# Sort stage of a graph network: pair-wise layout of the slot one-hot, and one half of a product handed to GpSimd

### Which function is being tuned?

```python
h = x @ W_in + b_in
for w1, b1, w2, b2, m1, c1, m2, c2 in layers:          # 4
    m = concatenate([h[row], h[col]], axis=1)          # row = src, col = dst
    m = silu(m @ w1 + b1)
    m = silu(m @ w2 + b2)
    agg = segment_sum(m, row, num_segments=N)
    z = silu(concatenate([h, agg], axis=1) @ m1 + c1)
    h = h + z @ m2 + c2
out = layernorm(x + h @ W_out + b_out)
```

### What was edited?

`iota_m` is kept for 2 tiles instead of 30, and `picks` is laid out as [15 pairs, 144 slots, 2 tiles] instead of [144 slots, 30 tiles]. Consecutive slots of one tile are thus 2 elements (4 bytes) apart instead of 30 (60 bytes). The comparison that makes it has as many elements as before, with an innermost run of 2. The receiver's half of `osd` (1,500 elements in each partition) is made by GpSimd instead of VectorE, with the semaphore `osd_d_set`; VectorE waits on it ahead of overwriting the oldest `oh`. The layout of `osd` stays.

```diff
-            iota_m = sb("iota_m", [P, CS, TG], BF16, early)
+            iota_m = sb("iota_m", [P, CS, 2], BF16, early)
...
-                picks = sb("picks", [P, 2, CS, TG], BF16, work)
+                picks = sb("picks", [P, 2, TG // 2, CS, 2], BF16, work)
...
@@ GpSimd
+            pool.wait_ge(bucket_set, 1)
+            for q in range(NQ):
+                pool.wait_ge(oh_set, q + 1)
+                if q >= 2:
+                    pool.wait_ge(put, q - 1)
+                G.tensor_tensor(osd[:, q % 2, 64:64 + NB, :], oh[:, q % (LEAD + 1), 0:NB, :],
+                                bc(sd[:, 1, tiles_of(q)], [P, NB, TG], 1), ALU.mult).then_inc(osd_d_set, 1)
...
@@ VectorE
+            v.sem_inc(bucket_set, 1)
...
-                halves = osd[:, s, :, :]
-                for w in range(2):
-                    V.tensor_tensor(halves[:, 64 * w:64 * w + NB, :], oh[:, q % (LEAD + 1), 0:NB, :],
-                                    bc(sd[:, w, at], [P, NB, TG], 1), ALU.mult).then_inc(osd_set, 1)
+                V.tensor_tensor(osd[:, s, 0:NB, :], oh[:, q % (LEAD + 1), 0:NB, :],
+                                bc(sd[:, 0, at], [P, NB, TG], 1), ALU.mult).then_inc(osd_set, 1)
...
                 if q + LEAD < NQ:
+                    v.wait_ge(osd_d_set, q)
                     one_hot(q + LEAD)
...
-                V.tensor_tensor(picks[:, s, :, :], iota_m[:, :, :], bc(idx[:, at], [P, CS, TG], 1),
+                V.tensor_tensor(picks[:, s, :, :, :], bc(iota_m[:, :, :], [P, TG // 2, CS, 2], 1),
+                                bc(idx[:, at].rearrange("p (k u) -> p k u", u=2), [P, TG // 2, CS, 2], 2),
                                 ALU.is_equal).then_inc(picks_set, 1)
...
@@ TensorE, place(q)
-                pe.wait_ge(osd_set, 2 * (q + 1))
+                pe.wait_ge(osd_set, q + 1)
+                pe.wait_ge(osd_d_set, q + 1)
...
-                    last = mm(put_ps[0:ROWS, s, :], osd[:, s, :, t], picks[:, s, :, t], start=t == 0, stop=t == TG - 1)
+                    last = mm(put_ps[0:ROWS, s, :], osd[:, s, :, t], picks[:, s, t // 2, :, t % 2], start=t == 0, stop=t == TG - 1)
```

More of the change, by code:

```diff
@@ L64, in build_gnn @@
     LEAD = BG + 2
-    assert L % 2 == 0 and NBA % NSG == 0 and 1 < ETAIL <= P and N % P and NB <= 64 and BG <= 32
+    assert L % 2 == 0 and NBA % NSG == 0 and 1 < ETAIL <= P and N % P and NB <= 64 and BG <= 32 and TG % 2 == 0
     MEAN = max(E - N, 0) / (NB * NQ)
@@ L284, in build_gnn @@
         turn = sem("turn")
+        bucket_set, osd_d_set = sem("bucket_set"), sem("osd_d_set")
         seq, base_set = sem("seq"), sem("base_set")
@@ L467, in _ @@
                                           (iota_i[:, :, :], [[1, VB * IB], [0, TG]], 0, 0),
-                                          (iota_m[:, :, :], [[1, CS], [0, TG]], 1, 0)):
+                                          (iota_m[:, :, :], [[1, CS], [0, 2]], 1, 0)):
                 G.iota(to, pattern, base=b0, channel_multiplier=mult,
```

### What did one profiled run look like?

The page is one execution under the profiler, slowest core; times in us unless marked ns, Lnnn a source line. Parts: engine busy times, 40 slices in busy tenths (PEclk is TensorE's granted clock), DMA queues, the critical chain, the costliest instruction groups (busy, mean ns, idle before and its releaser), DMA issues.

```text
span 4707.8 us, 153280 instructions
## 1 busy us (share of the span) xinstructions
PE 4122.5 (88%) x61934; PEld 3261.7 (69%) x61934; DVE 3602.5 (77%) x6196; ACT 1883.5 (40%) x3570; POOL 387.1 (8%) x518
## 2 busy tenths in 40 slices
PE   4799993299999994999999949999999499999994
PEld 4344441288888872888888728888887288888872
DVE  3666667299999972899999728999998289999983
ACT  1000000155555532555555325555554255555540
POOL 1000000100000001000000011000000110000000
PEclk8555555599999996999999969999999699999996
DMA  2000000245455532445555324455553154555531
GB/s 57 1 0 0 1 0 8 69 153 153 152 153 152 152 89 61 148 152 153 152 152 153 94 50 150 152 152 152 152 153 104 44 149 153 152 153 152 153 100 28
DMA packets 408933, 512.61 MB, mean 109 GB/s; under 512 B 141933, under 2 KB 199310, under 8 KB 408718
## 3 DMA queue, kind: packets, MB, share of 16 engines
q1 hardware_dynamic: 396917, 501.52, 36.4%
q0 software_dynamic: 7040, 7.10, 1.1%
q10 hardware_dynamic: 4860, 2.48, 0.2%
HBM read 493.12 MB, written 17.82 MB: 109 GB/s over the span
## 4 chain that ended last, share of the span: by engine, by line
PE 82%; issue 11%; DVE 3%; POOL 1%; DMA 1%; ACTq 1%; ACT 0%; POOLq 0%; DVEq 0%; SPq 0%
PE psum L1051 82%; ACTq L932 1%; POOL tab_a L514 1%; POOL tab_b L519 1%; DMA aggT<-in_x_dram 0%; DVE oh L634 0%; DMA gath<-dst_table,g_idx 0%; DMA spill_g<-dst_table,spill_at 0%; DVE a_i L661 0%; DMA records<-rec,pos_i 0%; DVE osd L666 0%; DVE recv L711 0%; POOL gath L498 0%; ACT xT L951 0%; DVE spill_d L704 0%
## 5 line engine op out<-in xcount | busy, mean ns | idle before, releaser
L1016 ACT ACTIVATE msg<-psum 128x512 f32<-128x512 f32 (+1 forms) x1000 | 554.4, 554 | 1078.6 <-PE psum L1051 1078.6
L1051 PE MATMUL psum<-pick,rows 125*64 125x512 bf16 (+1 forms) x6000 | 779.6, 368 | 217.8 <-ACT rows L997 217.8
L1051 PE MATMUL psum<-w_sb,s 128*128 128x128 f32 x7208 | 969.1, 275 | 1.2 <-ACT s L1033 1.2
L1051 PEld LDWEIGHTS psum<-w_sb,s 128*128 128x128 f32 x7208 | 948.5, 192 | 22.3 <-ACT s L1033 1.6
L1051 PEld LDWEIGHTS psum<-pick,tab_b 128*64 128x64 bf16 x36000 | 840.6, 113 | 164.8 <-issue 1.2
L1051 PE MATMUL psum<-pick,tab_b 128*64 128x80 bf16 (+5 forms) x36000 | 859.0, 199 | 0.0
L1051 PE MATMUL psum<-msg,pick_t 128*128 128x192 bf16 x7200 | 815.9, 254 | 12.0 <-DVE msg L854 12.0
L849 DVE TENSOR_TENSOR msg_r<-msg 128x512 f32<-128x512 f32 (+1 forms) x1000 | 635.9, 636 | 208.8 <-ACT msg L1020 201.9
L824 DVE TENSOR_SCALAR pick<-ids_bc,part 128x2048 bf16<-128x2048 bf16 (+1 forms) x1000 | 700.0, 700 | 45.3 <-DMA ids_bc<-dst_rows_d 41.0
L1006 ACT ACTIVATE s<-psum 128x512 f32<-128x512 f32 (+1 forms) x1000 | 557.8, 558 | 322.8 <-PE psum L1051 322.3
L1051 PEld LDWEIGHTS psum<-msg,pick_t 128*128 128x128 bf16 x7200 | 636.9, 147 | 51.2 <-issue 13.3
(11 more groups left out here) (227 smaller groups left out, 2479.5 us busy)
## 6 DMA issues: line engine op xcount, KB each, us to landing
ids_bc<-src_rows_d SPq DMA_DIRECT2D x800, 256.0 KB, 3.1
ids_bc<-dst_rows_d SPq DMA_DIRECT2D x800, 256.0 KB, 3.6
ids_bc<-src_rows_d SPq DMA_DIRECT2D x200, 128.0 KB, 2.7
ids_bc<-dst_rows_d SPq DMA_DIRECT2D x200, 128.0 KB, 3.0
msg<-dst_table SPq DMA_DIRECT2D x216, 32.0 KB, 1.7
src_table<-pick SPq DMA_DIRECT2D x40, 156.2 KB
dst_table<-pick SPq DMA_DIRECT2D x40, 156.2 KB
spill_g<-dst_table,spill_at POOLq DMA_INDIRECT x200, 3.3
```

The costliest lines, as they stand in the source:

```text
L1016: A.activation(msg[:, s, 0:tiles, :].rearrange("p t e -> p (t e)"), z_ps[:, s, 0:tiles * EH], ACT.Silu).then_inc(msg_set, 1)
L1051: return nc.tensor.matmul(o, a, b, start=start, stop=stop)
```

### How long did it take before?

| | |
|---|---|
| time, median of 3 | 4715.37 us |
| profiled execution | 4709.57 us, its span 4707.8 us |
| busy share of the span | PE 88%, PEld 69%, DVE 77%, ACT 40%, POOL 8% |
| placing matmuls | 1620, 414.2 us busy |
| their weight loads | 1620, 232.1 us busy |
| TensorE clock granted, in 40 slices | 8555555599999996999999969999999699999996 |

### What was expected?

TensorE bounds the sort's 54 rounds at 10.63 us each; afterwards VectorE and GpSimd holding each other up make 9.3 us, 1.3 less: 54 x 1.3 = 70 us off, so 4645 us, range 4550 to 4730.

### Did it help?

The edit saved 2.7% of the run time.

| | median of 4 | lowest to highest |
|---|---|---|
| before | 4716.44 us | 4711.45 to 4718.81 |
| after | 4591.46 us | 4582.51 to 4592.89 |

The ratio is 0.9732, with a 95% interval of 0.9716 to 0.9749. The median fell by 125 us; 4645 us was forecast, with a range of 4550 to 4730.

The account below looks back on a forecast made before the run.

Parts of the forecast that it names:

- TensorE set the pace, and the 60-byte step made its matmuls slow: Sort's 54 rounds: TensorE busy 94.8 of 100 us; placing matmuls take 253 ns each, put down partly to the 60-byte step.
- 135 ns: Placing matmul of 144 columns at half clock, scaled by columns from 90 ns; placing then takes about 4.1 us.
- The comparison keeps its 2.41 us in spite of innermost runs of 2: VectorE's comparison in each sort round, assumed to stay at 2.41 us, so VectorE's round comes to 6.4 us.
- The case for a slower kernel: Comparison takes twice 2.41 us and GpSimd's product still blocks VectorE: round about 11.8 us, time 4780 us; slower 0.17.
- GpSimd's product: "up to 3.8 us": GpSimd's 1,500-element product in each round, up to 3.8 us going by 967 ns for 384 elements.
- The two engines hold each other up: VectorE and GpSimd both read two operands from SBUF and block each other, so a round takes 9.3 us.
- VectorE's own 6.4: VectorE's round in the sort: 7.25 us less one product of about 0.9, if the comparison stays at 2.41 us.
- bounds of 8.4 and 10: Round: VectorE's two-operand work, about 4.6 us, plus 3.8 makes 8.4; up to 10 if none hides under VectorE's reduction.
- VectorE's round with both products at 7.25 us: VectorE's work in a sort round before the change: 68.2% of 10.63 us, 7.25 us.

### Why was the prediction right in direction and range, and where its sum missed?

The main cause of the 125 us is one thing: the 30 placing matmuls of a round read their moving operand with a step of 4 bytes instead of 60, and pass in 120 ns each instead of 253 at the same granted clock of 1.2 GHz. At this clock a round of TensorE shrinks from 10.6 us to 6.7, and VectorE, with 7.2 us of its own work, sets the pace instead. With that layout alone, and both products left on VectorE, the kernel took 4529.3 us, 184 less than before. The product on GpSimd alone gave 4714.0 us, no change, and on top of the layout it costs 62 us.

- **TensorE set the pace, and the 60-byte step made its matmuls slow.** Right. The prediction put the 253 ns down to the step, from a message round whose contiguous 192 columns pass in 90 ns at full clock, and expected 135 ns. Measured are 120, which is 144 columns at 1.2 GHz; 30 take 3.6 us instead of 7.6. (The 90 ns were 10 more than 192 columns at 2.4 GHz, and the scaling to 135 carried this over.) With a step of 20 bytes they took 267 ns and the kernel 4735.8 us. The Trainium skill, page "Advanced Engine Details and Errata", section SBUF Cachelines, says that SBUF has lines of 16 bytes and wants at least two accesses in one for full speed. By that, steps of 20 and 60 bytes are alike and one of 4 is free; the three measured durations agree, but for the 14 ns by which 20 bytes are slower. No step between 4 and 20 bytes was run, so no run shows where the cost begins.
- **The comparison keeps its 2.41 us in spite of innermost runs of 2.** Right: 2408 ns with the layout alone. The case for a slower kernel, double that, didn't come.
- **GpSimd's product: "up to 3.8 us", estimated from an operation on other types.** It was too long: unhindered it takes 2.8 us, and 3.7 on average in the changed kernel, where it waits for VectorE itself. This is the term that was mis-sized: with 2.8 in place of 3.8 the same sum gives a round of 8.3 us instead of 9.3.
- **The two engines hold each other up.** The mechanism was right, the term of the sum was not. The prediction took 9.3 us for a round, 2.9 above VectorE's own 6.4, a value chosen between bounds of 8.4 and 10. In the changed kernel VectorE was busy for 471.2 us of the sort, against 409.8 with the layout alone, which has one product more for each round (48.1 us). So it was held for 471.2 - (409.8 - 48.1) = 109.5 us, 2.0 for each of 54 rounds, and 6.4 + 2.0 makes 8.4. That is 0.9 us less in a round than forecast, some 48 us in all, and makes up most of the 55 us by which the forecast fell short of the gain (70 against 125). The mean distance of VectorE's reductions, all extras between rounds included, went from 10.98 us (the first starts at 148.4 us and the last of 54 at 730.3) to 8.68 (153.2 to 613.2), 2.3 less where 1.3 was expected.
- **What it didn't draw from its own numbers.** It had VectorE's round with both products at 7.25 us and with the held-up product at 9.3, and so had the answer that the second part of the change is a loss: 0.9 us of work is taken off VectorE for 2.0 us of holding. It summed both parts as one. That the loss is real and of this kind is shown by 4529.3 us without GpSimd's product, and by 4484.1 us where GpSimd only wrote (receivers left out) and VectorE was spared the product all the same. Nor is the hold the same everywhere: with the old layout, where VectorE had long waits for TensorE, it was 15.6 us over the sort in place of 109.5.
- **The reason for the hold.** The Trainium skill, page "SBUF — State Buffer", section Who interferes with whom, says that a VectorE instruction with two SBUF inputs contends with a GpSimd instruction that reads SBUF, not with one that only writes, and that the loser blocks fully. The traces agree for operations with two inputs: one of 0.18 us lasted 2.80 us, until 0.04 us after the product's end; with GpSimd filling instead of multiplying, VectorE's product was back at 931 ns from 1141. One-operand operations were blocked as well: the 30-element shift took 848 ns on average instead of 174, and where it lasted 2.76 us it too ended 0.04 us after GpSimd's product. What makes these wait was not tried by itself.

The granted clock rose from 0.50 to 0.77, which the prediction didn't foresee, but that is not the main cause. At the half clock TensorE needs 3.6 us for placing and 3.1 for count and rank, 6.7 together, which is less than VectorE's 7.16 in the kernel with the layout alone. It isn't worth nothing either: where count and rank ran at the half clock, VectorE's reduction waited up to 0.59 us for them. An estimate from that: had each of the 54 rounds waited 0.58 us, it would be 31 us, and the changed kernel has 9.6 (14.0 without the 4.45 ahead of the first reduction), so the higher clock is worth some 22 us of the 125. No run held the clock down to show it.

### What carries over to other kernels?

Where a bf16 matmul's moving operand is read with a step of 20 bytes or more, compare its pace with its columns; here each column cost twice its time, and the producer could write a 4-byte step at no cost by keeping runs of 2 elements. Before elementwise work goes from VectorE to GpSimd, set the work saved (here 0.93 us) against GpSimd's duration for the same (2.8 us) wherever both read SBUF and VectorE is or will be the pace. And measure the parts of a change apart: here one brought 184 us and the other gave 62 of them back.

### What did the runs show of the hardware that was not expected?

- The granted clock stayed at 0.50 through the whole sort while TensorE was busy for 95 of 100 us with the 60-byte or 20-byte step. With the 4-byte step it was busy for 61 of 100 us in the changed kernel and 66 with the layout alone, and was granted a mean of 0.77 and 0.76. Whether the slow reading is what keeps the clock down was not tried by itself.
- The weights of the placing matmuls kept their 60-byte step, and that didn't keep the matmuls from passing in 120 ns at the half clock, the time of their 144 columns. So at this clock the step cost on the moving side alone. At the full clock they were slower than their columns, 70 ns against 60 (144 / 2.4): in the kernel whose GpSimd only fills, the 30 at 456.13 us are followed by the next matmul 2.10 us later. Whether the weights' step is the reason wasn't tried.

```profile
456.13 2.26 PE L1062 MATMUL psum<-picks,osd 128*128 128x144 bf16 x30
458.23 0.38 PE L1062 MATMUL psum<-oh,tri_sel 128*128 128x510 bf16 x1
```

- A step of 20 bytes was slower than one of 60 (267 against 253 ns). The runs don't show why.
- GpSimd's filling without reads still held some one-operand operations of VectorE: those of 510 elements took a mean of 677 ns instead of 416, and the two of 30 elements 206 and 226 instead of 174. Together that is some 9 us over the sort, against 109.5 by the product. The product itself did not hold the operations of 510 elements (416 ns in the changed kernel). The runs don't show why.
